# More source rows picked by TensorE per body in a four-layer graph network, with two PSUM banks for picks and a new order of instructions

## The edit

Layers 0, 2 and 3 pick the rows of 3, 4 and 3 steps per body instead of 2, 3 and 2, so that 29, 28 and 29 steps are gathered where it was 30, 29 and 30. `PICK_HANDS` (hands from one pick to the next) becomes 2 everywhere (it was 4 in layers 0 and 3), and with it a pick's 25 products come in 2 bursts (13 and 12) instead of 3 (9, 9 and 7) there. In these layers a hand's two groups share a PSUM bank, 256 columns apart, and the picks alternate between banks 2 and 3 in all three. VectorE makes a hand's one-hots (and weighs, where it does) ahead of a pick's comparison, not behind it; TensorE does the small products of the score stages ahead of a pick's burst.

```diff
-PICKS = {0: 2, 1: 0, 2: 3, 3: 2}
+PICKS = {0: 3, 1: 0, 2: 4, 3: 3}
...
-                pick_banks = (4, 5) if L == 2 else (4, 4)
+                pick_banks = (2, 3)
                 spread_src = ps[:, 7 if L == 0 else 6, 0:P]
+
+            def group_sums(h, g):
+
+                return ps[:, (h % DEPTH) * GPH + g, 0:W] if L == 1 else ps[:, h % DEPTH, g * 256:g * 256 + W]
...
                         for h in range(HANDS):
-                            if PN and not isinstance(i, int) and h % PICK_HANDS == 0 and h // PICK_HANDS < PN:
-                                if h // PICK_HANDS + 1 < PN:
-                                    pick_hots_of(i, q, h // PICK_HANDS + 1)
-                                else:
-                                    pick_hots_of(i + 1, 1 - q, 0)
                             ahead = h + LEAD
                             if L in (1, 3) and ahead < HANDS:
                                 weigh(i, q, ahead)
...
                             if L != 3:
                                 hot(i, ahead)
+                            if PN and not isinstance(i, int) and h % PICK_HANDS == 0 and h // PICK_HANDS < PN:
+                                if h // PICK_HANDS + 1 < PN:
+                                    pick_hots_of(i, q, h // PICK_HANDS + 1)
+                                else:
+                                    pick_hots_of(i + 1, 1 - q, 0)
                             if h == 0 and L != 2:
                                 scale_acc(i)
...
-                                dve.tensor_tensor(a, a, ps[:, (h % DEPTH) * GPH + g, 0:W], ALU.add).then_inc(flushed, 1)
+                                dve.tensor_tensor(a, a, group_sums(h, g), ALU.add).then_inc(flushed, 1)
...
-                                mm = pe.matmul(ps[:, (h % DEPTH) * GPH + j // GROUP, 0:W], hots[s], rhs,
+                                mm = pe.matmul(group_sums(h, j // GROUP), hots[s], rhs,
                                                start=(j % GROUP == 0), stop=(j % GROUP == GROUP - 1))
                             mm.then_inc(multiplied, 1)
+                            if h in stages[L] and not last:
+                                stages[L][h](i + 1, 1 - q)
                             if picks:
                                 pick(i, q, h)
-                            if h in stages[L] and not last:
-                                stages[L][h](i + 1, 1 - q)
```

## What the kernel has to compute

```python
edge_index = jnp.stack([src, dst])
h = jnp.maximum(_layernorm(x), 0.0)
x = x + _L0_gnn_ref(h, mask, W, attn, src, dst)               # softmax over edges, 1 head
h = jnp.maximum(_layernorm(x), 0.0)
x = x + _L1_gnn_ref(h, edge_index, edge_attr_16, ...)         # 3 heads, with edge features
h = jnp.maximum(_layernorm(x), 0.0)
x = x + _L2_gnn_ref(h, edge_index, W, b, W_dict, b_dict)      # normalised sum, 8 projections
h = jnp.maximum(_layernorm(x), 0.0)
x = x + _L3_gnn_ref(h, edge_index, W_proj, W_skip, a_src, a_tgt)   # 8 heads

# the core of each layer, here of the first
score = leaky_relu(h @ attn)[src]
ex = jnp.exp(score - segment_max(score, dst)[dst])
a = ex / segment_sum(ex, dst)[dst]
h_new = segment_sum(h[src] * a[:, None], dst)
```

## Baseline

| quantity | before |
|---|---|
| time, median of 3 runs | 4589.59 us (4586.62 to 4592.68) |
| the profiled execution, its span | 4583.31 us, 4581.5 us |
| TensorE (PE) busy, weight loads (PEld) | 66%, 44% |
| VectorE (DVE) busy | 60% |
| ScalarE (ACT) busy | 41% |
| GpSimd (POOL) busy | 67% |
| mean granted TensorE clock | 0.777 of full speed |
| gathers in the loops (L382) | 2 x 1452, mean 0.96 us |

### One profiled run, no edit

How to read it: one execution, slowest core, us unless ns; L and a number is a source line. 1 busy time by engine, 2 the same in 40 slices (tenths; PEclk the granted TensorE clock), 3 DMA queues, 4 the chain that set the end, 5 groups by cost and what they waited for, 6 DMA issues and landing times. The chain is left out here.

```text
span 4581.5 us, 76201 instructions
## 1 busy us (share of the span) xinstructions
PE 3015.7 (66%) x14770; PEld 2010.0 (44%) x14771; DVE 2741.8 (60%) x8471; ACT 1874.1 (41%) x5456; POOL 3071.5 (67%) x3189
## 2 busy tenths in 40 slices
PE   6477766665267777777754777777756566666664
PEld 5344444444134333344443545454432345444453
DVE  3466555565556666666685666566635455555555
ACT  1255555555066656656651000000014455555555
POOL 4577777774377777777505777777752777777773
PEclk6577777777588888888886888888858677777776
DMA  6244343434223323332302222221221333333333
GB/s 145 80 111 114 110 113 107 117 105 92 66 73 83 83 72 82 83 83 74 70 4 55 53 53 53 53 53 53 53 36 38 86 83 83 83 83 83 84 84 43
DMA packets 166446, 352.41 MB, mean 77 GB/s; under 512 B 58626, under 2 KB 86357, under 8 KB 165729
## 3 DMA queue, kind: packets, MB, share of 16 engines
q0 software_dynamic: 102016, 214.32, 21.2%
q1 hardware_dynamic: 64096, 135.14, 9.0%
HBM read 310.11 MB, written 39.92 MB: 76 GB/s over the span
## 5 line engine op out<-in xcount | busy, mean ns | idle before, releaser
L382 POOL DMA_INDIRECT gath<-table,idx_ring x1452 | 1399.1, 964 | 471.8 <-issue 413.1
L382 POOL DMA_INDIRECT A<-table,idx_ring x1452 | 1392.9, 959 | 442.6 <-issue 416.7
L851 DVE TENSOR_TENSOR A<-A,ps 128x133 f32 (+3 forms) x1664 | 596.1, 358 | 988.9 <-PE ps L1008 455.1
L1008 PE MATMUL ps<-weighted,onehot 128*128 128x133 f32 (+2 forms) x4160 | 924.5, 377 | 233.8 <-DVE onehot L661 147.4
L1008 PEld LDWEIGHTS ps<-weighted,onehot 128*128 128x128 f32 x4160 | 699.2, 231 | 411.5 <-issue 246.5
L982 PE MATMUL ps<-A 128*128 128x384 bf16 (+1 forms) x3000 | 646.0, 371 | 0.0
L624 DVE TENSOR_TENSOR A<-ps,node_no 128x3200 bf16<-128x3200 f32 x122 | 425.6, 3489 | 143.1 <-PE ps L959 110.6
L661 DVE TENSOR_SCALAR onehot<-iota_row,dst_step 128x128 f32<-128x128 f32 x2096 | 471.5, 298 | 9.2 <-issue 4.5
L253 POOL DMA_INDIRECT gath<-table,idx_step x128 | 135.2, 1057 | 465.0 <-DMA table<-hs 168.7
L982 PEld LDWEIGHTS ps<-A 128*128 128x128 bf16 x3000 | 329.4, 110 | 234.5 <-issue 94.9
L574 ACT COPY idx_ring<-idx_step 128x32 int32 (+1 forms) x104 | 22.6, 218 | 956.7 <-DMA A<-table,idx_ring 439.5
(11 more groups left out here) (399 smaller groups left out, 4004.6 us busy)
## 6 DMA issues: line engine op xcount, KB each, us to landing
A<-hot_rows SPq DMA_DIRECT2D x52, 512.0 KB
dst_hi<-hot_rows SPq DMA_DIRECT2D x52, 512.0 KB
gath<-table,idx_ring POOLq DMA_INDIRECT x1452
A<-table,idx_ring POOLq DMA_INDIRECT x1452
A<-dst_rows SPq DMA_DIRECT2D x26, 512.0 KB
dst_hi<-dst_rows SPq DMA_DIRECT2D x26, 512.0 KB
hot_rows<-A SPq DMA_DIRECT2D x26, 512.0 KB
hot_rows<-dst_hi SPq DMA_DIRECT2D x26, 512.0 KB
```

The lines of the kernel that those rows point to most:

```text
L382: pool.indirect_dma_start(ring[q][:, s, 0:width], None, table, bass.IndirectOffsetOnAxis(ap=idx_ring[:, q, s:s + 1], axis=0)).then_inc(row ...
L851: dve.tensor_tensor(a, a, ps[:, (h % DEPTH) * GPH + g, 0:W], ALU.add).then_inc(flushed, 1)
L1008: mm = pe.matmul(ps[:, (h % DEPTH) * GPH + j // GROUP, 0:W], hots[s], rhs, start=(j % GROUP == 0), stop=(j % GROUP == GROUP - 1))
```

## A guess before measuring

GpSimd's back-to-back gathers were taken to bound the three layers with picks. Gains of 13 us (first), 20 us (fourth) and 28 us (third) sum to 61 us: 4590 - 61 = 4529 us, range 4498 to 4578 us.

## Timing with the edit

The kernel now needs 1.6% less time.

| quantity | before | after |
|---|---|---|
| time, median | 4588.81 us (4586.62 to 4592.68) | 4518.3 us (4512.07 to 4521.52) |
| ratio after to before | | 0.9844, 95% interval 0.9827 to 0.9861 |
| the profiled execution's span | 4581.5 us | 4519.7 us |
| VectorE busy, TensorE busy | 60%, 66% | 67%, 70% |
| mean granted TensorE clock | 0.777 | 0.831 |

A forecast was written before the change was run, and what follows sets the result against it.

The forecast's parts named there:

- The limit: Layers with picks: GpSimd's back-to-back gathers set the end, 1.26 us each; one fewer per body gives 30 us per layer.
- Third layer: Third layer's loop: TensorE has several microseconds of row waits per body, so nearly all the gain survives, 28 us.
- Fourth layer: Fourth layer's loop: VectorE's slack of 4.7 us less 1.26 just fits the 3 us added; gain 20 us.
- the new orders a share: Fourth layer: one-hots and small products put first shorten its chain, counted toward the 20 us; no separate size.
- First layer: First layer's loop: VectorE's added work exceeds its remaining slack, so about half the gain survives, 13 us.
- 3 us of added VectorE work per body: VectorE: comparison and sum add 4.04 us per body, some idle time between adds comes back, net about 3 us.
- 2.2 us of slack: First layer, VectorE: 3.5 us of row waits per body, of which the shorter GpSimd time takes 1.26, leaving 2.2.
- The second layer: Second layer's loop: it has no picks and stays as it was.
- the sum, 61 us: Whole kernel: gains of 13, 20 and 28 us in first, fourth and third layers, taken off 4590 us.
- The strongest counter-case: Larger pick bursts delay the hands, VectorE sets first and fourth layers, third gains nothing: 4615 us; chance of slower 0.07.

## Review

### Why the prediction was right, and where steps of it missed

The main cause of the 70.5 us (4588.8 to 4518.3 us) is that 72 indirect gathers fewer go through GpSimd, which issued them back to back in the three layers with picks; the rows of these 72 steps are picked instead, that is, multiplied by TensorE out of the table in SBUF. With one gather per body put back into the changed kernel, into a scratch tile that nobody reads, it took 4612.2 us, 94 us more; with the old numbers of picks (and the spacing that follows from them) and all else changed it took 4589.1 us, ratio 1.001 (1.000 to 1.002) to the kernel before. The numbers of picks carry the gain; banks and orders without them bring none.

- **The limit, right.** The prediction took GpSimd as the limit, since a gather's 0.956 us and 0.30 us of issue followed each other without another wait while VectorE and TensorE waited for rows. The put-back gather showed it: 0.944 + 0.30 us on GpSimd, and loops 25.3, 29.8 and 37.5 us longer, where 24 gathers are worth 24 x 1.25 = 30 us. The Trainium skill (Perfetto Trace Analysis, section DMA Instruction — SWDGE (GPSIMD)) says that the interval in the profile of a DMA that GpSimd issues ends when its descriptors have been made, not when its data have moved. By that, what was saved is GpSimd's time for descriptors. The runs agree with that reading in so far as the loops shrank with the gathers at a mean DMA share of about 0.4 of the 16 engines in the first layer; the put-back gather adds its data as well, so no run separates the two.
- **Third layer, right.** It was given 28 us and gained 29.2, nearly the 30 us of its gathers. TensorE still waited for rows there after the change (79.7 us in 39 waits between 2850 and 4200 us).
- **Fourth layer, size right, reasons in part wrong.** It was given 20 us and gained 23.7. The slack was there: VectorE's wait for rows fell from 4.7 to 1.1 us at a time in the half of the ring that the prediction read, and over both halves from (37.8 + 26.4) / 15 = 4.3 to (8.5 + 2.4) / 12 = 0.9 us. But the prediction also gave the new orders a share, and neither shows one by itself: the fourth loop took 947.7 us with both, 947.3 us with VectorE's order undone and 941.3 us with TensorE's undone; with both undone and two banks it was not run. What held the gain below 30 us are the gathers: the 696 of the new loop took 0.970 us each on the mean, the 720 of the old one 0.962 us, some 6 us in all.
- **First layer, the term that was mis-sized.** The prediction set 3 us of added VectorE work per body against 2.2 us of slack and let only 13 of the 30 us survive; 25.3 came. The term is the 3 us, which came out as about 2. From 400 to 1000 us GpSimd does 478 gathers before and 474 after, at 30 and 29 per body 15.9 and 16.3 bodies. Per body VectorE's busy time rose from 22.5 to 26.3 us, while its idle time other than for rows fell from 12.1 to 10.4 us; its waits for rows, 3.0 us, went away. That it stayed at 2 hangs on VectorE's order, which the prediction had not counted here. With that order undone, the comparisons ahead of the one-hots, the first layer's loop took 957.8 us, a gain of only 1.6 us over the 959.4 of before; with it, 934.1 us. In the kernel with the order undone VectorE stood 26.7 us, in 24 waits ahead of its comparisons, until TensorE had spread the source numbers; before the change and with the whole change it was 0.3 us. So the wait comes with the third pick in two banks and the new order keeps it away, which is worth 23.7 us in the first layer and nothing in the other two.
- **What was taken as staying, and did not.** The second layer has no picks and the prediction let it stay as it was, but its loop took 8.1 us more (1064.0 for 1055.9 us), and the stretches outside the loops 8.3 us more. That the sum, 61 us, lies so near to the difference of the profiled spans, 61.8 us, is therefore luck: the three loops gained 78.2 us, 17 more than the sum, and 16.4 us were lost elsewhere.
- **The strongest counter-case, not borne out.** It had the larger bursts delay the hands and the time come out at 4615 us; no rows give the 25 us that this lies above the time before. With the picks in two banks by turns the bursts delay nothing that shows. A loss came with one bank: with one pick bank in the first and fourth layer and all else changed the kernel took 4917.4 us, ratio 1.073 (1.070 to 1.075), because TensorE stood 38.9 us of 200 until VectorE had summed the pick before. The prediction did not speak of the banks; without the second one a third pick, two hands behind the last, costs more in those layers than it saves. The Trainium skill (Perfetto Trace Analysis, section Matmuls) advises to let independent groups of matmuls rotate through PSUM banks, so that one group's evacuation overlaps the next group's products. This run agrees, at 399 us for 48 bodies.

With the gather put back the fourth layer's loop is 13.8 us longer than before the change, and 13.4 us of that are in its 720 gathers, which were busy for 705.7 us in place of 692.3. Left open: why gathers of that layer take longer, and the second layer's 8 us.

### What to carry to other kernels

Find the engine that issues without a wait while the others wait for it, count what one of its instructions costs with its issue time, and price a change that moves work off it by that; then check each stage for slack, and ask which new waits the added work brings on the receiving engine and whether an order of instructions keeps them away (here 26.7 us in one loop). When producer bursts come closer together, give them a second bank first: here picks two hands apart in one bank cost 192 and 212 us in two loops, while the order of TensorE's small products cost nothing once the bank was free. A part of a change that brings nothing alone (banks and orders, ratio 1.001) can still be what the gain depends on.

### What the runs showed of the hardware that was not expected

The second layer's loop, with the same instructions in every kernel, took 1055.9 and 1055.8 us in the two kernels with the old numbers of picks (before the change, and with the old numbers put back), and 1064.0 to 1068.5 us in the six with the new numbers, also in the one that differs from the kernel before by these numbers alone (1067.0 us). So neither the banks nor the orders make the difference. In VectorE's waits in 1000 us of that loop the largest difference stands ahead of its weighing (a_edge) and its one-hots (wbuf). Before, 1300 to 2300 us:

```profile
DVE a_edge L818 <- issue: 16.2, 6, 3.1
DVE wbuf L661 <- issue: 14.7, 11, 1.6
DVE a_edge L818 <- PE ps L1008: 13.7, 5, 3.0
```

and after, 1280 to 2280 us:

```profile
DVE a_edge L822 <- issue: 44.1, 19, 3.0
...
DVE a_edge L822 <- PE ps L1012: 7.8, 3, 2.8
```

The wait without a releaser is 44.1 us where both places together had 30.9, and up to 3 us long at a time; with the waits for TensorE at the same place it is 51.9 us where it was 44.6, near to the 8 us of the loop. The Trainium skill (Runtime: NRT & Kernel Launch, section Instruction fetch mechanics) says that a taken branch out of the fetched window waits until the target's page has been fetched. Code that moved because the loops with picks grew could change such waits; no run here tests that.

The granted TensorE clock was higher with the fuller engine: in the first layer, from 600 to 800 us, the added products went with a mean of 0.89 of full speed after the change, where it was 0.78 before, and the mean of a pick's product fell from 404 to 364 ns. This is not what made the kernel faster: with the gather put back the mean clock of the whole run was still 0.82, at 4612.2 us, and of the two kernels with one order undone the one with the lower clock was the faster (0.817 at 4504.1 us, 0.843 at 4541.7 us).
